# Three stages between the expert blocks as one program in periods by batch

### What is the reference?

```
# layer 0, second half: shared expert + two routed experts per token
shared = (silu(h @ sg.T) * (h @ su.T)) @ sd.T
x = x + gb0 * (shared + sum over 2 chosen experts of w[t,e] * expert_e(h))
# layer 1, first half: long convolution with prog = ph^t (ph complex, one per feature)
h = layernorm(x) * (1 + ca) + sa
conv = ifft(fft(prog * pinit) * fft(h))[:L]
x = x + ga * real(conv + last * prog * ph)
# layer 1, second half: router with capacity; rank = number of earlier tokens with that expert
h = layernorm(x) * (1 + cb) + sb
probs = softmax(h @ router_w.T); k_probs, k_idx = top_k(probs, 2)
keep = rank < capacity              # ranks run over all tokens of all batches
buf[expert, slot] = h               # rows that experts read
x = x + gb * (h + sum over 2 of k_probs * expert_out[expert, slot])
```

### Which lines change?

Combination, recurrence and layer 1's router become one program, `middle`, in six periods: in period p, batch p is combined, batch p - 1 goes through the recurrence and batch p - 2 through the router. Norm statistics and their short chain run per batch. The router's modulation is done by ScalarE on turned rows (norm before the transposes, scale and shift after them), once plain and once with the gate, and TensorE turns both back; VectorE adds the gated one to x, ScalarE copies the plain one for the send. ScalarE also does the first scaling of the combination. Three PSUM banks are filled in one fixed order by all three stages. The rounding of the first layer-1 weights goes from the router into the start of the layer-1 expert blocks. The shared projection of layer 0 runs over the blocks of features in the outer loop, with two banks open. The core of the diff:

```diff
+        first_layer(nc, A, env)
+        second_layer(nc, A, env, out)
...
                     if shared:
-                        for u in range(2):
-                            bk = dd_bank()
-                            for t in range(2):
-                                for k in range(FK):
+                        pair = [dd_bank() for _ in range(2)]
+                        for k in range(FK):
+                            pe.wait_ge(a_done, gi * FK + k + 1)
+                            for u in range(2):
+                                for t in range(2):
                                     c = (2 * u + t) * P
-                                    if c == 0:
-                                        pe.wait_ge(a_done, gi * FK + k + 1)
                                     for q, (pa, pw) in enumerate(PASSES):
-                                        i = pe.matmul(bk[:, t * D:(t + 1) * D], aT[:, pa, k, c:c + P],
+                                        i = pe.matmul(pair[u][:, t * D:(t + 1) * D], aT[:, pa, k, c:c + P],
                                                       w_part[:, pw, WIN + k * D:WIN + (k + 1) * D],
-                                                      start=k == 0 and q == 0, stop=k == FK - 1 and q == 2)
-                            i.then_inc(dd_ready, 1)
+                                                      start=t == 0 and k == 0 and q == 0, stop=k == FK - 1 and q == 2,
+                                                      skip_group_check=True)
+                                if k == FK - 1:
+                                    i.then_inc(dd_ready, 1)
...
-            pool.sem_inc(w_ready, 1)
...
+            round_set0(act, env, 1)
...
+            rest_of_set0(dve, env, 1).then_inc(w_ready, 1)
...
+def middle(nc, A, env):
...
+        fills = [f for p in PERIODS for f in
+                 ([(k, (p - 2) * UB + u) for u in range(UB) for k in ("h", "gated")] if 0 <= p - 2 < BATCH else [])
+                 + ([("rec", (p - 1) * UB + u) for u in range(UB)] if 0 <= p - 1 < BATCH else [])]
+        fill_of = {f: i for i, f in enumerate(fills)}
+
+        def wait_bank_free(pe, i):
+
+            if i >= 3:
+                kind, q = fills[i - 3]
+                pe.wait_ge({"rec": x_rec, "h": kept, "gated": x2_done}[kind], q + 1)
...
+            def gather(b):
+
+                for t in range(TPB):
+                    T = b * TPB + t
+                    if b > 0:
+                        pool.wait_ge(summed, T - TPB + 1)
+                    for c in range(2):
+                        pool.indirect_dma_start(y[:, t, c, :], None, env["y0"].ap(),
+                                                bass.IndirectOffsetOnAxis(ap=get0[:, c, T:T + 1], axis=0)
+                                                ).then_inc(fetched[t], 16)
+
+            def before_scan(b):
+
+                pool.wait_ge(hT_done, (b + 1) * KD * NGB)
+                if b > 0:
+                    pool.wait_ge(y_ready, b * KD)
+                for k in range(KD):
+                    pool.tensor_tensor(r[:, k, 1, :], coef[:, 1, k, :], hT[:, k, :], ALU.mult).then_inc(pre_im, 1)
...
+            def past_scan(b):
+
+                for k in range(KD):
+                    pool.wait_ge(scanned, (b * KD + k) * 2 + 2)
+                    pool.tensor_tensor(r[:, k, 1, :], rot[:, 1, k, 0:SEQ], r[:, k, 1, :], ALU.mult).then_inc(turned_im, 1)
...
+            def send(b):
+
+                pool.wait_ge(routed, b + 1)
+                pool.wait_ge(kept, (b + 1) * UB)
+                for t in range(TPB):
+                    T = b * TPB + t
+                    for c in range(2):
+                        pool.indirect_dma_start(slots, bass.IndirectOffsetOnAxis(ap=put1[:, c, T:T + 1], axis=0),
+                                                hall[:, T % (2 * TPB), :], None, bounds_check=slots.shape[0] - 1,
+                                                oob_is_err=False).then_inc(sent[b % 2], 16)
...
+            gather(0)
...
+            gather(1)
+            for p in range(1, BATCH + 3):
+                if p - 1 < BATCH:
+                    before_scan(p - 1)
+                if 0 <= p - 3:
+                    send(p - 3)
+                if p - 1 < BATCH:
+                    past_scan(p - 1)
+                if p + 1 < BATCH:
+                    gather(p + 1)
...
+            modulation_product(pe, m)
+            turn_modulation(pe, env, m, range(6))
+            pe.wait_ge(columns_set, 1)
+            for p in PERIODS:
+                if 0 <= p - 1 < BATCH:
+                    turn_xn(p - 1)
+                if 0 <= p - 2:
+                    g0 = (p - 2) * NGB
+                    turn_xl(g0)
+                    turn_xl(g0 + 1)
+                    turn_back(g0)
+                    scores(g0)
+                    turn_back(g0 + 1)
+                    scores(g0 + 1)
+                if 0 <= p - 1 < BATCH:
+                    turn_y(p - 1)
+                if 0 <= p - 2:
+                    ranks(p - 2)
 
...
+            def weigh(b, t):
+
+                T = b * TPB + t
+                act.wait_ge(fetched[t], 32 * (b + 1))
+                if T >= TPG:
+                    act.wait_ge(added, T - TPG + 1)
+                act.activation(s1[:, T % TPG], y[:, t, 0], ACT.Copy, scale=weight0[:, 0, T:T + 1]).then_inc(weighed, 1)
...
+            def copy_lT(b, g):
+
+                gg = b * NGB + g
+                act.wait_ge(xl_used, (gg + 1) * TPG)
+                if gg >= 2:
+
+                    act.wait_ge(lg_ready, gg - 1)
+                    act.wait_ge(bk_ready, fill_of["gated", (gg - 1) * TPG // 2 - 1] + 1)
+                for k in range(KD):
+                    act.activation(lT[:, gg % 2, k, :], ltp[k][:, :], ACT.Identity, scale=mod_col[:, SCALE_B, k, b:b + 1],
+                                   bias=mod_col[:, SHIFT_B, k, b:b + 1]).then_inc(lT_done, 1)
+                    act.activation(gT[:, gg % 2, k, :], ltp[k][:, :], ACT.Identity, scale=gate_scale[:, k, b:b + 1],
+                                   bias=gate_shift[:, k, b:b + 1]).then_inc(lT_done, 1)
...
+            for p in PERIODS[1:]:
+                R, L = p - 1 < BATCH, p >= 2
+                if R:
+                    norm_recurrence(p - 1, 0)
+                    copy_hT(p - 1, 0)
+                    norm_recurrence(p - 1, 1)
+                    copy_hT(p - 1, 1)
+                if p < BATCH:
+                    for t in range(TPG):
+                        weigh(p, t)
+                if L:
+                    norm_router(p - 2, 0)
+                    copy_lT(p - 2, 0)
+                    norm_router(p - 2, 1)
+                    keep(p - 2, 0)
+                    copy_lT(p - 2, 1)
+                    keep(p - 2, 1)
+                for u in range(2):
+                    if p < BATCH:
+                        weigh(p, TPG + 2 * u)
+                        weigh(p, TPG + 2 * u + 1)
+                    if L:
+                        keep(p - 2, 2 + u)
+                if L:
+                    exponentials(p - 2)
...
+            def combine(b, tiles):
+
+                pair = [(b * TPB + t, t) for t in tiles]
...
+            def norm_columns(b, ready):
+
+                tiles = slice(b * TPB, (b + 1) * TPB)
+                batch_norm(dve, env, tiles, norm, nm)
+                dve.scalar_tensor_tensor(out=shift_n[:, tiles], in0=mean[:, tiles], scalar=-1.0, in1=rstd[:, tiles],
+                                         op0=ALU.mult, op1=ALU.mult).then_inc(ready, 1)
...
+            def scan(b):
+
+                dve.wait_ge(hT_done, (b + 1) * KD * NGB)
+                if b > 0:
+                    dve.wait_ge(y_ready, b * KD)
+                for k in range(KD):
+                    dve.tensor_tensor(r[:, k, 0, :], coef[:, 0, k, :], hT[:, k, :], ALU.mult).then_inc(pre_re, 1)
+                dve.wait_ge(derived, 6)
+                for k in range(KD):
+                    decay = rho[:, k:k + 1].to_broadcast([P, SEQ])
+                    for i, ready in enumerate((pre_re, pre_im)):
+                        dve.wait_ge(ready, b * KD + k + 1)
+                        dve.tensor_tensor_scan(r[:, k, i, :], decay, r[:, k, i, :], first_c[:, i, k, b:b + 1],
+                                               ALU.mult, ALU.add).then_inc(scanned, 1)
+                    dve.wait_ge(scanned, (b * KD + k) * 2 + 1)
+                    dve.tensor_tensor(r[:, k, 0, :], rot[:, 0, k, 0:SEQ], r[:, k, 0, :], ALU.mult).then_inc(turned_re, 1)
+
+            def difference(b):
+
+                if b > 0:
+                    dve.wait_ge(bk_ready, fill_of["rec", b * UB - 1] + 1)
+                for k in range(KD):
+                    dve.wait_ge(turned_re, b * KD + k + 1)
+                    dve.wait_ge(turned_im, b * KD + k + 1)
+                    dve.tensor_tensor(yT[:, k, :], r[:, k, 0, :], r[:, k, 1, :], ALU.subtract).then_inc(y_ready, 1)
...
+            def add_gated(b, u):
+
+                i = fill_of["gated", b * UB + u]
```

(156 more changed lines are left out.)

487 lines of the change are left out of this document (269 added, 218 removed).

### What did one profiled run look like?

One profiled execution on the slowest core, in us unless ns is written; L12 is line 12 of the kernel. 1 busy time (PEld: TensorE's weight loads), 2 busy tenths in 40 slices (PEclk: granted clock), 3 DMA queues, 4 the chain that ended last, 5 costly groups with the idle time before them and its releaser, 6 DMA issues. The chain is left out here.

```text
span 2148.9 us, 26675 instructions
## 1 busy us (share of the span) xinstructions
PE 1584.5 (74%) x8736; PEld 1249.7 (58%) x8736; DVE 1309.4 (61%) x2674; ACT 832.3 (39%) x1438; POOL 646.5 (30%) x426
## 2 busy tenths in 40 slices
PE   5988989866988099999997012153099999999970
PEld 2434444425777088888886002143088999999960
DVE  4867676765665567777774749988233343333455
ACT  2666665633433054545442012022044444444320
POOL 4002020001144544444443744307511011111146
PEclk8989898977999599999999555555599999999985
DMA  8400000000011544444442330012212221222225
GB/s 298 157 1 1 1 0 0 1 1 30 1 39 47 211 144 146 146 146 146 146 147 89 86 110 0 0 40 86 99 61 73 89 72 48 73 80 82 61 78 162
DMA packets 116362, 171.85 MB, mean 80 GB/s; under 512 B 9912, under 2 KB 84024, under 8 KB 116032
## 3 DMA queue, kind: packets, MB, share of 16 engines
q1 hardware_dynamic: 104000, 137.37, 19.5%
q0 software_dynamic: 12288, 33.57, 4.9%
HBM read 108.73 MB, written 62.18 MB: 80 GB/s over the span
## 5 line engine op out<-in xcount | busy, mean ns | idle before, releaser
L2323 PE MATMUL ex_gp<-ex_hT,w_part 128*128 128x432 f32 x1152 | 251.5, 374 | 26.9 <-DVE ex_aT L2427 25.0
L2323 PEld LDWEIGHTS ex_gp<-ex_hT,w_part 128*128 128x128 f32 x1152 | 224.0, 197 | 42.9 <-DVE ex_aT L2427 30.9
L2076 POOL TENSOR_TENSOR w_part<-staging,w_part 128x2048 fp32r<-128x2048 f32 (+1 forms) x44 | 163.1, 3728 | 242.4 <-ACT w_part L2139 242.4
L2352 PE MATMUL ex_yp<-ex_aT,w_part 128*128 128x432 f32 x1152 | 231.4, 359 | 0.0
L2352 PEld LDWEIGHTS ex_yp<-ex_aT,w_part 128*128 128x128 f32 x1152 | 214.7, 188 | 8.9
L2381 ACT ACTIVATE ex_gp<-ex_gp 128x432 f32<-128x432 f32 x192 | 99.7, 519 | 297.6 <-PE ex_gp L2323 297.6
L2427 DVE TENSOR_TENSOR ex_aT<-ex_gp,ex_aT 128x432 fp32r<-128x432 f32 x192 | 114.0, 606 | 137.0 <-ACT ex_aT L2385 137.0
L2289 POOL TENSOR_TENSOR w_part<-staging,w_part 128x2048 fp32r<-128x2048 f32 x14 | 63.7, 4571 | 376.8 <-ACT w_part L2377 376.8
L1487 POOL DMA_INDIRECT slots<-dn_hall,put x128 | 135.2, 1056 | 135.1 <-DVEq L1796 98.1
L2183 DVE TENSOR_TENSOR ex_aT<-ex_a,ex_aT 128x512 fp32r<-128x512 f32 x92 | 160.0, 1739 | 2.3
L2121 PE MATMUL ex_dd<-w_part,ex_aT 128*128 128x256 f32 x1104 | 143.4, 286 | 1.4
(11 more groups left out here) (307 smaller groups left out, 3097.2 us busy)
## 6 DMA issues: line engine op xcount, KB each, us to landing
slots<-zero SPq DMA_DIRECT2D x70, 256.0 KB, 4.0
staging<-L_ffn_w SPq DMA_DIRECT2D x16, 1024.0 KB, 8.5
staging<-L_ffn_gate_w SPq DMA_DIRECT2D x23, 512.0 KB, 5.0
staging<-L_ffn_up_w SPq DMA_DIRECT2D x23, 512.0 KB, 6.0
staging<-L_ffn_down_w SPq DMA_DIRECT2D x23, 512.0 KB, 7.4
ex_rows<-slots SPq DMA_DIRECT2D x23, 512.0 KB, 4.0
y<-ex_ysb SPq DMA_DIRECT2D x23, 512.0 KB, 3.1
ex_rows<-slots SPq DMA_DIRECT2D x24, 432.0 KB
```

Of the source, the lines that this page charges most:

```text
L2076: i = pool.tensor_tensor(w_part[par][:, 1, c], staging[par][:, c], w_part[par][:, 0, c].bitcast(F32), ALU.subtract)
L2323: mm = pe.matmul(gp[f % NA][:, 0:BLK], w_part[s // NB1 % 2][:, pw, c:c + P], hT[:, ph, k, :], start=k == 0 and q == 0, stop=k == KD - 1 an ...
L2352: mm = pe.matmul(yp[j][:, 0:BLK], w[:, pw, c:c + P], aT[:, pa, k, :], start=k == 0 and q == 0, stop=k == FK - 1 and q == 2)
```

### What were the times without the change?

| what | us |
|---|---|
| time, median of three | 2150.45 |
| the profiled execution: time, span | 2150.61, 2148.9 |
| busy in the span: TensorE, VectorE, ScalarE, GpSimd | 1584.5, 1309.4, 832.3, 646.5 |
| last store of a layer-0 expert block issued, at | 1165.38 |
| first gather of the combination, at | 1169.47 |
| first statistics after the combination, at | 1267.64 |
| first router row modulated, at | 1401.70 |
| last routing's end (VectorE turns to the next weights), at | 1511.48 |
| last send issued, at | 1542.61 |
| first transposes of a layer-1 expert block, at | 1555.10 |
| VectorE, L2522 scaling of fetched rows, 32 times | 11.0 |
| VectorE, L400, L404, L1817, L1822, 32 times each | 14.0, 14.0, 12.0, 12.0 |
| VectorE, L1350 scans, 16 times | 45.0 |
| VectorE, L1983 remainder of the first layer-1 weights, once | 4.4 |

### Faster or slower?

The edit saved 2.5% of the run time.

The changed kernel took 2094.55 us (median of four runs, 2090.41 to 2097.26) against 2148.27 us for the kernel before on the same chip: a ratio of 0.9748, 95% interval 0.9716 to 0.9779, 53.7 us saved. The profiled execution has a span of 2090.6 us, 58.3 less than the 2148.9 of before.

| stretch | before | after | difference |
|---|---|---|---|
| start to the first router transposes of the shared expert (ahead of what the change touches) | 492.9 | 490.1 | -2.8 |
| from there to the first transposes of layer 0's expert blocks | 256.3 | 246.0 | -10.3 |
| from there to the last store issued by these blocks | 416.2 | 416.3 | +0.1 |
| from there to the first transposes of layer 1's expert blocks | 389.7 | 344.1 | -45.6 |
| from there to the end | 593.8 | 594.1 | +0.3 |

What follows compares the result with a forecast made beforehand. Idle time, with no engine full, was taken to decide: 245 us of VectorE work plus 95 idle is 340 against 388, 48 saved; rounding gives back perhaps 3, the projection saves 5 net. Forecast 2100 us, range 2078 to 2128.

Steps and rivals of the forecast that it cites:

- The main cause: Between the expert stages: gathers and sends run beside other batches' scans and routings, two stage boundaries go; 388 us become 340.
- the second term: VectorE between the expert stages: scaling, router modulation and first rounding leave, batch norm chains come; 274 us become about 245.
- the norm chains by batch: Normalisation by batch on VectorE: eight short chains, about 4 us for two, add some 24 us.
- The idle time left: VectorE between the expert stages: 95 us of idle allowed beside 245 us of work; idle time decides.
- the opening: Start of the stretch between the expert stages: 25 us of idle allowed.
- waits on GpSimd: Middle of the stretch between the expert stages: 25 us allowed for VectorE waiting on GpSimd.
- the last batch's norm chain: Last batch in the stretch between the expert stages: 10 us of idle allowed.
- the last sends, their landing and the row load: End of the stretch: 35 us allowed for the last 16 sends, their landing and the next program's rows.
- The strongest way to the other side: GpSimd's in-order queue serialises periods to about the three stages' cost; with exposed rounding and per-batch chains 2165; slower overall: 0.04.
- The price of a gather or send: GpSimd's gathers and sends: about 1.3 us apiece, so 16 take some 21 us.
- The first weights' rounding: Moved behind the stage, it runs beside the row load and gives back perhaps 3 us.
- The shared projection by feature block: Most of the 20.4 us wait for the second operand is hidden, next logits wait for a bank: 5 us net.

### Why the prediction came out right, and where its steps were off

The forecast was 2100 us with a range of 2078 to 2128, and 2094.55 was measured. The main cause of the gain is that combination, recurrence and router run side by side on different batches: kept one after the other in the same program, they took all of it back and 16.5 us more (2167.0 against 2150.5). The work taken from VectorE is the second cause: put back with the periods kept, it cost 25.7 of the 45.6 us that the stretch between the expert stages had lost. Step by step:

- The main cause was put as overlap: gathers and sends of one batch beside scans and routings of others. That is what the runs bear out as the condition of the whole gain: with the same instructions on the same engines but the three stages kept in periods of their own, the stretch between the expert stages took 415.2 us instead of 344.1, and the kernel 2167.0, more than the 2150.5 of the kernel before beside it. (Pulled apart, the kernel also lacks overlaps that the old stages had within themselves, so the 71.1 us between the two stretches bound the worth of the overlap from above rather than measure it against the old staging.) In one program in periods, VectorE's waits are filled with another batch's work: with its old work put back on it, it was idle for only 80.1 us of the stretch, against 115.7 in the kernel before.
- The work taken from VectorE was the second term (274 us down to about 245). 247.0 was measured, in part by luck: its own terms (274 less 11 for the scaling, 41 for the modulation and 4.4 for the rounding, plus 24 for the norm chains by batch) give 242, and it used 245. The 24 were right (the chains took 31.5 us, against 7.5 before). What it left out is that other operations changed their length: the weighted additions of the combination took 17.8 us against 14.0, and the scans 47.1 against 45.0. With the scaling and the router's modulation put back on VectorE, and the periods kept, the stretch took 369.8 us, so 25.7 of the 45.6 us saved there go with that work and 19.9 remain without it. What the same relief is worth in the old stages, one after the other, no run shows. If the two pieces add, nearly all of the 25.7 is the modulation: the scaling alone, put back, cost 2.7. A prediction that subtracts moved work from the sum treats both pieces alike; by the runs the scaling, put back, cost 2.7 us for 13.8 of operations, and both pieces 25.7 us for 60.0. Of the scaling's 13.8, 8.0 never reached VectorE's busy time, as the weighted additions (3.9 us) and the scans (1.9) among others were shorter in that run; why they were is not shown. The Trainium skill, "Perfetto Trace Analysis", section "Optimizing Scalar/DVE Operations", says that handing some work from VectorE to ScalarE may make sense where VectorE is saturated. Over this stretch it was not, with 289.7 of 369.8 us busy while the two pieces were on it, and handing them over paid 25.7 us all the same; in the changed kernel VectorE came near it only in places (57.4 of 60 us busy where three batches are in hand).
- The idle time left was allowed as 95 us, and 97.1 was measured. Its parts: the opening was put at 25, and the start, the scaled gathers, the modulation's products and the first recurrence rows cost 18 (3.4 + 4.6 + 1.4 + 8.6); waits on GpSimd at 25, and 19.0 was measured; the last batch's norm chain at 10, and it was 10.1; the last sends, their landing and the row load at 35, and from the last routing's end at 1462.3 to the first transposes at 1496.5 it was 34.2. About 16 us of short waits and gaps in between were not allowed for. That the sum came so near is luck in part: opening and GpSimd were allowed 13 us more than they cost, and the gaps nothing.
- The strongest way to the other side was GpSimd's queue in order, making the periods cost as much as the stages did, at 2165. The mechanism is there, but VectorE waited for it in two periods of six only: with the sends moved behind both products the stretch shortened by 16.9 us and the kernel took 2078.3. The price of a gather or send, put at 1.3 us, was a little low: with the pause before it, one took 1.5 (64 sends 96.7 us, 64 gathers 93.3).
- The first weights' rounding, moved behind the stage, was put at 3 us given back. From the first transposes to the first product it is 4.9 us after and 3.5 before, so it gave back 1.4.
- The shared projection by feature block was put at 5 us, and this step was undersized. The stage shortened by 10.3; with the old loop put back alone it grew by 6.6 and the kernel by some 7 (2101.7 against 2094.6), so the term that the loop explains is 6.6 rather than 5. Its reason was incomplete: the wait for a bank, which was to take back what the hidden wait gave, took 2.2 us; TensorE was busy for 3.6 us more, with two stretches at a granted clock of 0.50 behind what waits were left, and the wait for the next stage's first rows grew by 3.0. Of the other 3.7 us, 3.2 are the projection's matmuls, which with the same loop took 62.3 us in the kernel before and 59.1 in that run; the granted clock was 0.73 in two groups of them and 1.00 in the same two there. That this belongs to the change is not shown. With 48 forecast for the stretch and 45.6 measured, the two errors have opposite signs and partly cancel.

### What carries over to other kernels?

Where stages that follow each other wait on different engines, running them in periods by batch can turn waits into places for work: here the three stages took 344.1 us so and 415.2 kept apart. Work moved off the busy engine need not be worth its own time: the scaling was worth a fifth of it (2.7 of 13.8 us), and together with the router's modulation it was over two fifths (25.7 of 60.0). And in a pipelined program write each in-order queue so that what another engine waits for comes first; here 16 sends ahead of two products, in two of the periods, cost 17 us.

### What did the runs show of the hardware?

GpSimd's indirect sends lengthen while VectorE scans and multiplies. Timeline of GpSimd in the changed kernel (start, length, instruction, idle before), around 1312 to 1337 us:

```profile
1310.88 0.97 POOL L2445 DMA_INDIRECT slots<-md_hall,put  x1 [0.30 <-issue]
...
1313.79 3.03 POOL L2445 DMA_INDIRECT slots<-md_hall,put  x1 [0.30 <-issue]
...
1319.36 3.07 POOL L2445 DMA_INDIRECT slots<-md_hall,put  x1 [0.30 <-issue]
1322.74 1.94 POOL L2445 DMA_INDIRECT slots<-md_hall,put  x1 [0.31 <-issue]
...
1334.84 0.97 POOL L2445 DMA_INDIRECT slots<-md_hall,put  x1 [0.30 <-issue]
```

VectorE in the same time and, ahead of it, a pair of scans of the period before with the product that GpSimd ran beside it (timeline, as above):

```profile
1258.19 3.25 POOL L2434 TENSOR_TENSOR md_r<-rot_all,md_r 128x1024 f32<-128x1024 f32 x1 [4.47 <-DVE md_r L2715]
1259.15 6.68 DVE L2715 TENSOR_TENSOR_SCAN md_r<-rho,md_first_c,md_r 128x1024 f32<-128x1024 f32 x2
...
1319.31 4.59 DVE L2715 TENSOR_TENSOR_SCAN md_r<-rho,md_first_c,md_r 128x1024 f32<-128x1024 f32 x2
1323.81 1.20 DVE L2718 TENSOR_TENSOR md_r<-rot_all,md_r 128x1024 f32<-128x1024 f32 x1
...
1339.60 4.39 DVE L2727 TENSOR_TENSOR md_yT<-md_r 128x1024 f32<-128x1024 f32 x2 [7.80 <-POOL md_r L2434]
```

Beside the scans and the product behind them a send takes 1.94 to 3.07 us; once VectorE waits, 7.8 us up to 1339.60, it takes 0.97. It takes 0.97 also beside some other work of VectorE, as at 1310.88 beside its short norm operations. With the stages pulled apart, and so away from the scans, a send took 974 ns in the mean, against 1211 overlapped; with both pieces of work back on VectorE it took 1557. VectorE's scans lengthen too, beside GpSimd's products: a pair that met one took 6.68 us together (the row at 1259.15), while a pair that ran beside sends alone took 4.59 (the row at 1319.31), 2.3 each. In the mean a scan took 2.98 us in the changed kernel and 3.37 pulled apart.

The Trainium skill, "SBUF — State Buffer", section "SBUF: two separate sides", says that VectorE and GpSimd hold one pair of ports in turn, for a whole instruction each, and that the loser waits; of VectorE's operations this concerns those in a two-port mode, or with two inputs in SBUF against a GpSimd operation that reads SBUF. These rows agree in kind: 1.94 to 3.07 us for a send beside scans and products, 0.97 once VectorE waits. So overlap has its price in this kernel, and what was shown is only that it is smaller than the gain.
